# Attention and FP4 linear layer: the softmax shift's split and four step numbers moved within a head

### What does this kernel compute?

```python
# x: (4, 2048, 256); 16 heads of 16; all in float32
xn = (x - mean(x)) / sqrt(var(x) + 1e-5)
q, k, v = (xn @ w.T, split in 16 heads, for w in (w_q, w_k, w_v))
weights = softmax(q @ k.T / 4)                 # per batch and head, 2048 x 2048
attn = concat(weights @ v) @ w_o.T
ffn = fp4_blocks(xn, delta_act) @ fp4_blocks(weight, delta_w).T + bias
out = x + attn + ffn
```

### What does the change do?

The sums are inverted after step 4 instead of 6. The turn moves from step 10 to step 12, the linear layer's product and the first half of the attention tile's from 12 to 13 (its second half from 13 to 14), and the sum from 13 to 14. On POOL, the split of the next head's shift moves ahead of the attention tile's product (and of two products of the last batch's tail). The plan of the PSUM ring is derived from the step numbers and follows them.

```diff
-INVERSE_T, TURN_T, PRODUCT_T, SUM_T = 6, 10, 12, 13
+INVERSE_T, TURN_T, PRODUCT_T, SUM_T = 4, 12, 13, 14
...
                 pool.wait_ge(s_xe, g)
                 pool.tensor_tensor(f_xb[:], f_x[:, u % 2], bias_b[:], ALU.add).then_inc(s_fp, 1)
+                if not (last and u == SLOTS - 1):
+                    split_shift(g + 1)
                 if finish:
                     pool.wait_ge(s_al, 3 * 16 * (g - H + 1))
                     pool.wait_ge(s_xm, g)
...
                                        ALU.mult).then_inc(s_ta, 1)
-                if not (last and u == SLOTS - 1):
-                    split_shift(g + 1)
 
             all_heads(head)(pool)
```

### What does the profiler show before the change?

How to read it: one execution, slowest core, us unless ns; L and a number is a source line. 1 busy time by engine, 2 the same in 40 slices (tenths; PEclk the granted TensorE clock), 3 DMA queues, 4 the chain that set the end, 5 groups by cost and what they waited for, 6 DMA issues and landing times.

```text
span 3085.6 us, 76422 instructions
## 1 busy us (share of the span) xinstructions
PE 2867.7 (93%) x26052; PEld 839.2 (27%) x26052; DVE 2557.8 (83%) x2634; ACT 2361.6 (77%) x4424; POOL 731.3 (24%) x1218
## 2 busy tenths in 40 slices
PE   7998999999999999998989999999999999899798
PEld 4641222222222222222222222222222222222223
DVE  7769999999988788888878989798888888788631
ACT  3324999899988788877878888788887787788663
POOL 1002222222221222222122212222122212212310
PEclk9987999999999899989999999899999999899876
DMA  5770111111111111111111111111111111111201
GB/s 183 218 226 4 36 37 37 37 37 36 37 38 47 36 39 43 44 33 42 47 34 40 43 47 45 31 45 44 45 41 34 43 44 34 39 46 43 54 21 37
DMA packets 169100, 159.59 MB, mean 52 GB/s; under 512 B 43483, under 2 KB 143195, under 8 KB 168279
## 3 DMA queue, kind: packets, MB, share of 16 engines
q1 hardware_dynamic: 168759, 154.88, 17.5%
HBM read 102.89 MB, written 51.23 MB: 50 GB/s over the span
## 4 chain that ended last, share of the span: by engine, by line
issue 56%; PE 25%; POOL 12%; DVE 3%; ACT 1%; POOLq 1%; SPq 1%; DMA 0%; ACTq 0%; DVEq 0%
PE ps_o L768 10%; PE ps_s L782 9%; PE ps_s L715 3%; DVE maxes L1027 2%; POOL f_c L549 2%; PE ps_m L723 1%; POOL f_c L554 1%; POOL f_c L543 1%; POOL f_c L545 1%; POOL f_c L552 1%; POOL f_xs L535 1%; ACT probs L663 1%; POOL f_qs L557 1%; POOL f_xn L532 1%; PE ps_m L741 1%
## 5 line engine op out<-in xcount | busy, mean ns | idle before, releaser
L1027 DVE TENSOR_REDUCE maxes<-ps_m 128x1 f32<-128x1024 f32 x2048 | 2371.2, 1213 | 340.8 <-PE ps_m L741 330.5
L663 ACT ACTIVATE probs<-ps_s 128x512 f32<-128x512 f32 x4096 | 2217.2, 596 | 377.3 <-PE ps_s L782 327.7
L768 PE MATMUL ps_o<-probs,vop 128*32 128x256 f32 x16384 | 1375.2, 412 | 6.0 <-ACT probs L663 1.9
L782 PE MATMUL ps_s<-qop,kop 50*128 50x512 f16 x4096 | 1329.5, 402 | 48.2 <-issue 31.2
L741 PE MATMUL ps_m<-kop,qop 48*128 48x512 f16 x4096 | 1328.3, 401 | 15.2 <-DVE maxes L1027 11.1
L768 PEld LDWEIGHTS ps_o<-probs,vop 128*32 128x32 f32 x16384 | 339.6, 111 | 823.5 <-issue 499.8
L782 PEld LDWEIGHTS ps_s<-qop,kop 50*128 50x128 f16 x4096 | 267.8, 95 | 990.7 <-ACT probs L663 827.0
L564 POOL TENSOR_TENSOR a_tile<-a_raw,a_inv 128x256 f32<-128x256 f32 x48 | 34.7, 722 | 1366.6 <-DMA a_inv<-inverses 1366.6
L741 PEld LDWEIGHTS ps_m<-kop,qop 48*128 48x128 f16 x4096 | 265.6, 95 | 89.8 <-DVE maxes L1027 84.2
L509 POOL TENSOR_SCALAR shift_unit<-negmax 128x16 f32<-128x16 f32 x64 | 13.0, 203 | 641.5 <-DVE negmax L1032 641.5
L650 ACT ACTIVATE shift_rows<-ps_s 32x128 f16<-32x128 f16 x64 | 17.0, 265 | 163.9 <-PE ps_s L749 163.9
(11 more groups left out here) (108 smaller groups left out, 1029.9 us busy)
## 6 DMA issues: line engine op xcount, KB each, us to landing
qop<-parts SPq DMA_DIRECT2D x384, 64.0 KB, 2.2
kop<-parts SPq DMA_DIRECT2D x384, 64.0 KB, 2.2
parts<-split SPq DMA_DIRECT2D x64, 256.0 KB, 3.3
values<-vbuf SPq DMA_DIRECT2D x16, 1024.0 KB, 5.9
vop<-values SPq DMA_DIRECT2D x64, 256.0 KB, 2.7
x_in<-x SPq DMA_DIRECT2D x16, 512.0 KB, 6.5
f_x<-x SPq DMA_DIRECT2D x64, 128.0 KB, 2.0
attn<-o_raw SPq DMA_DIRECT2D x252, 32.0 KB, 1.6
```

Source lines behind the costliest of these rows:

```text
L663: act.activation(probs[:, t % 2, j], ps_s[:, RING["score", t, j][0]], ACT.Exp, scale=SCALE).then_inc(s_pr, 1)
L768: mm = pe.matmul(ps_o[32 * j:32 * j + VE, cols], vop[:, s, t], probs[:, t % 2, j, cols], start=(t == 0 and half == 0), stop=(t == KB - 1), ...
L782: pe.matmul(ps_s[:, RING["score", t, j][0]], kop[0:KS, u, t * P:(t + 1) * P], qop[0:KS, u, j * QC:(j + 1) * QC], start=True, stop=True).th ...
L1027: dve.tensor_reduce(maxes[:, par, tile, p:p + 1], ps_m[:, p], AX.XY, ALU.max).then_inc(s_mx, 1)
```

### How fast was the old version?

| what | value |
|---|---|
| time, median of 3 | 3076.1 us |
| profiled execution: its own time / its span | 3087.35 us / 3085.6 us |
| busy share PE / DVE / ACT / POOL | 93% / 83% / 77% / 24% |
| mean granted TensorE clock | 0.925 of full speed |
| DVE maxima, L1027, x2048 | 2371.2 us busy, mean 1213 ns |
| ACT exponentials, L663, x4096 | 2217.2 us busy, mean 596 ns |
| PE turn of the shift, L749, x64 | 16.0 us busy, idle before it 117.0 us, released by POOL L514 |
| POOL attention tile, L564, x48 | 34.7 us busy, idle before it 1366.6 us, released by DMA a_inv |

### What was predicted before the run?

The prediction took a stop per late head at the shift's turn as the limit: 48 x 5 = 240 us off gives 2836 us, idle time alone 2912. It chose 2850 us, nearer the first, range 2812 to 2920.

### Did it help?

The edit saved 7.3% of the run time.

The changed kernel took 2854.9 us, median of four runs (2847.8 to 2857.6), against 3076.3 us of the kernel before beside it (four runs, 3075.7 to 3081.7): a ratio of 0.927 (95% interval 0.925 to 0.929), 221.5 us less. The profiled execution after took 2857.6 us with a span of 2855.8 us, 229.8 us less than the span before.

A forecast was written before the change was run, and what follows sets the result against it.

The forecast's parts named there:

- the stop vanishes: Last 48 heads, step 10: TensorE's wait for the next head's shift should vanish, the shift being written by about 2022.6 us.
- some 5 us of slack from the later turn: Moving the turn of the next head's shift to step 12 gives it some 5 us more.
- The idle time, "163.9 us, all in the heads that have such a product, 3.4 us each": ScalarE's idle time before its copy of the shift, placed in heads with an attention tile's product: 163.9 us, 3.4 each.
- only the idle time goes: Case where the change removes just ScalarE's idle time before its copy of the shift: 164 us gained, 2912 us.
- The 240 us from the heads, 44.8 to 39.7 us: Late heads' ScalarE time falls from 44.8 to 39.7 us if the clock recovers: 48 x 5 = 240 us, 2836 us.
- the clock recovers with the stop: Condition for 39.7 us per late head; the granted clock was 0.93 in a late stretch, 0.99 in the first heads.
- The way to a slower kernel, sums not yet loaded at step 4: Reciprocal at step 4 blocks VectorE's maxima: 4 us in 63 heads, 252 us lost, 3164 us; chance of slower 0.025.
- the forecast had 3.3: Inverses leave about 3.3 us sooner than behind the old reciprocal at 2016.49, because VectorE reaches step 4 near 2011.9.

### Why was the prediction right, and which terms were off?

The forecast was 2850 us with a range of 2812 to 2920; 2854.9 us were measured. The main cause of the outcome: in the last 48 heads TensorE no longer stops at the turn of the next head's shift. The stops were 119.5 us of ScalarE's idle time, now none, and the clock that they pulled down accounts for about as much again: time at half clock fell from 463 to 154 us. With the split alone moved the kernel took 2851.1 us; with forty-six stops of 2.4 us, 111 us in all, put back into that kernel by extra additions on POOL alone, it took 3071.3 us, close to the 3076.3 us before the change.

**That the stop vanishes** held. The forecast had the shift written about 1.3 us after the maxima, and some 5 us of slack from the later turn; the trace after has 1.3 us and 5.4 us.

**That one part of the change would do** was not said; the forecast told the parts as if each had its work. Three parts were run, and each is enough: the split moved alone measured 2851.1 us, the four step numbers alone 2860.0, the inversion at step 4 alone 2853.3. The shift was late by about 2.5 us, and each part makes up that much: the split's place by not waiting for the inverses at all, the earlier inversion by starting the product 0.5 us ahead of the maxima instead of 3.1 us behind them. That the turn two steps later would be enough by itself is likely, since the forecast's two steps are about 4.6 us, but it was not run alone. The differences among the three are within the spread of the runs.

**The idle time, "163.9 us, all in the heads that have such a product, 3.4 us each"** was misread. 44.4 us of it is one wait ahead of the first head, which both kernels have. The page's row for that copy has a count of 64 for the instruction but none for the waits; the view of the line says 48 waits, one more than there are late turns. The true term is 119.5 us, so the cautious case of the forecast, "only the idle time goes", should have read 2957 us instead of 2912.

**The 240 us from the heads, 44.8 to 39.7 us** was the right way to price it, since it holds the clock as well. Its size was off, and the end of the kernel was left out. From the 17th copy of the shift to the last there are 47 heads; they took 2095.7 us before (870.7 to 2966.4), 44.6 us each, and 1902.9 us after (878.4 to 2781.3), 40.5 us each: 193 us instead of 240. The forecast's 39.7 us for a late head came from the first heads, of which only one in 13 takes longer than the rest (42.9 us instead of 38.0). Most late heads now take 39.1 us, but every fourth takes 43.6 to 45.9. The part that is missing came from the end of the kernel, which the forecast had not looked at. The last head ran at half clock in the profile before; from the last copy of the shift to the end it is 119.2 us there and 79.8 us in the kernel with the split alone moved, where the copy is in the same step: 39 us. The two errors nearly cancel, so that 2850 came within 5 us of the measured time is in part luck.

**That the clock recovers with the stop** held, and this decides between 2957 and 2855 us. The trace before shows the granted clock at 0.50 for about 10 us behind a stop of 2.74 us, with eight value products taking 1.08 us instead of 0.64. The Trainium skill, in "TensorE: Matmul & The Clock Gate" (section "HAM oscillation — how this bites in real kernels"), describes a matmul loop with a wait of 3 to 5 us for a DMA in each turn, where the price of the clock is paid again every time. The trace agrees in kind, with 463 us at half clock with 47 stops and 154 with none, though the stops here were mostly shorter, 1.4 to 3.1 us, and a stop of 1.3 us put back by POOL's additions left the clock as it was in about half of the heads. By that page of the Trainium skill a microsecond at half clock costs half a microsecond; here it measured 0.36 to 0.45. A likely reason, not tested, is that the other engines keep their pace: at half clock a maximum on VectorE took 1.22 us and two exponentials on ScalarE 1.08 us, as at full clock.

**The way to a slower kernel, sums not yet loaded at step 4**, did not come. The reciprocal waited for them once in 63 heads, for 10.2 us, where the kernel before had one wait of 18.1 us. The inverses left 2.7 us sooner, counted from the load of the sums (7.94 us after it instead of 10.62); the forecast had 3.3.

What stays open: why one stop put back ahead of the last head left two of four runs at 2861 to 2862 us (mean clock 0.973), some 10 us above the kernel without it, and two at 2888 to 2892 (0.960 to 0.962). Only one of the latter has a trace. The kernel before falls into two like groups, some 34 us apart (3049 to 3059 us at 0.938 to 0.940, 3085 to 3097 us at 0.924 to 0.928). That its last head, too, runs at half clock in some executions and not in others would explain it, but only one execution of the second kind has a trace.

### What carries over to other kernels?

When an engine that everything depends on stops once per turn of a loop, price the stop by the length of a whole turn with and without it, clock included, and not by its idle time: here the stops cost about twice their own time. On an engine that takes its instructions in order, as POOL did here, put the work that others wait for ahead of the work that itself waits for a DMA; a small late item needs only one of several repairs, so test the parts alone before crediting all of them. Split an idle total by its number of waits before dividing it by the number of turns, and look at the end of the kernel by itself.

### What did the runs show of the hardware?

A single short stop can leave TensorE at half clock long after it, in some runs and not in others. With one stop of 2.3 us put back ahead of the last head, the granted clock in the profiled run was 0.50 in every stretch from 2770 to 2850 us, and so it was in the kernel before, from 2985 to 3045 us; by their mean clock of 0.973, two of the four runs with that one stop did not stay at half. An earlier stop of like length in the kernel before, of 2.74 us at 1045 us, was followed by a clock of 0.99 again after about ten microseconds. The last head's work is lighter, since it makes no row scores; whether that is the reason was not tested. The records show TensorE busy for the whole of those stretches, 20.00 of 20 us, though it does 102 products where it did 182 at full clock: a full busy share does not mean full speed.

The other thing is a pause at every fourth head, in both kernels. In the kernel after, TensorE's waits that nothing explains, in 900 to 2750 us (us in total, times, longest):

```profile
PE ps_s L782 <- issue: 32.1, 11, 4.5
```

That is one per four heads, as many as the loop's body holds, and about half of those heads' extra 4.5 to 6.8 us. The granted clock over each of these heads is 0.89 or 0.96, and 1.00 over the other heads of the loop, so about half of the 154 us at half clock that are left lie behind these pauses. What the pause is was not tested.
